# Embedding and expert down projection: three products of 192 columns into one PSUM range instead of one of 384 and one of 192

**Profile.** The page is one execution under the profiler, slowest core; times in us unless marked ns, Lnnn a source line. Parts: engine busy times, 40 slices in busy tenths (PEclk is TensorE's granted clock), DMA queues, the critical chain, the costliest instruction groups (busy, mean ns, idle before and its releaser), DMA issues.

```text
span 396.9 us, 8178 instructions
## 1 busy us (share of the span) xinstructions
PE 328.5 (83%) x2236; PEld 307.5 (77%) x2237; DVE 253.7 (64%) x776; ACT 173.3 (44%) x373; POOL 197.3 (50%) x353
## 2 busy tenths in 40 slices
PE   2839898999989999999999599762149999999981
PEld 2839797989979989899889499562039988888981
DVE  1725577879979979889799763525224555655652
ACT  1702374675755746746637435000024433334430
POOL 2004437558558476486494701300253776676533
PEclk9978888999989989999999655565559999999998
DMA  7732004041150330410200000000111111111000
GB/s 211 184 106 81 27 15 160 2 129 46 29 165 4 87 105 6 132 53 16 70 2 26 1 17 11 2 19 9 39 32 31 32 38 39 28 28 37 19 20 20
DMA packets 16616, 20.62 MB, mean 52 GB/s; under 512 B 7046, under 2 KB 12820, under 8 KB 16396
## 3 DMA queue, kind: packets, MB, share of 16 engines
q1 hardware_dynamic: 12556, 17.15, 15.0%
q0 software_dynamic: 4032, 3.12, 3.4%
HBM read 16.83 MB, written 3.25 MB: 51 GB/s over the span
## 4 chain that ended last, share of the span: by engine, by line
PE 28%; POOL 22%; issue 17%; DVE 14%; DMA 9%; SPq 5%; POOLq 2%; DVEq 1%; ACT 1%; ACTq 0%
DMA hid<-hrow 6%; PE bank L1455 5%; PE bank L1403 4%; POOL rows L426 4%; PE bank L613 3%; SPq L716 2%; PE bank L643 2%; DMA rows<-hid,idg 2%; DVE acc L1245 2%; POOL out L437 2%; POOL rs L833 2%; POOL h L818 2%; POOL h L817 2%; PE bank L1401 2%; PE bank L1521 2%
## 5 line engine op out<-in xcount | busy, mean ns | idle before, releaser
L1403 PE MATMUL bank<-WT,xTh 128*124 128x384 f32 x256 | 82.1, 378 | 0.1
L1401 PE MATMUL bank<-WT,xTl 128*124 128x192 f32 x240 | 62.9, 262 | 0.0
L1403 PEld LDWEIGHTS bank<-WT,xTh 128*124 128x124 f32 x256 | 50.3, 196 | 0.3 <-issue 0.3
L1245 DVE SCALAR_TENSOR_TENSOR acc<-taps,cw,acc 128x240 f32<-128x240 f32 (+2 forms) x96 | 44.7, 466 | 5.5 <-ACT acc L980 5.5
L1401 PEld LDWEIGHTS bank<-WT,xTl 128*124 128x124 f32 x240 | 47.5, 198 | 0.0
L643 PE MATMUL bank<-W2s,hTh 128*124 x108 | 34.2, 365 | 6.3 <-DVE hTl L577 6.3
L1455 PE MATMUL bank<-xnh,WIh 96*128 96x248 f32 x112 | 34.4, 307 | 0.5 <-DVE xnl L1158 0.3
L1455 PE MATMUL bank<-xnh,WIl 96*128 96x248 f32 x112 | 33.5, 299 | 0.0
L1455 PE MATMUL bank<-xnl,WIh 96*128 96x248 f32 x112 | 33.5, 299 | 0.0
L426 POOL DMA_INDIRECT rows<-hid,idg x18 | 25.8, 1435 | 12.2 <-issue 12.2
L437 POOL DMA_INDIRECT out<-res,ids x18 | 24.6, 1369 | 13.6 <-issue 13.6
(11 more groups left out here) (194 smaller groups left out, 887.9 us busy)
## 6 DMA issues: line engine op xcount, KB each, us to landing
xraw<-in_x SPq DMA_DIRECT2D x16, 512.0 KB, 4.9
w1raw<-in_L_ffn_W SPq DMA_DIRECT2D x6, 288.0 KB
w2raw<-in_L_ffn_W SPq DMA_DIRECT2D x6, 288.0 KB, 5.3
wtraw<-in_L_tok_W SPq DMA_DIRECT2D x2, 768.0 KB, 7.1
hid<-hrow SPq DMA_DIRECT2D x16, 94.0 KB
wiraw<-in_L_attn_W_in SPq DMA_DIRECT2D x1, 676.5 KB, 11.7
CT<-BC SPq DMA_DIRECT2D x8, 62.0 KB, 5.5
woraw<-in_L_attn_W_out SPq DMA_DIRECT2D x1, 288.0 KB
```

What stands on the lines that cost most here:

```text
L1245: st.did(ve.scalar_tensor_tensor(a[:, :, back * SB:T], p[:, :, 0:T - back * SB], cw[:, i, TAPS - 1 - back:TAPS - back], a[:, :, back * SB: ...
L1401: te.matmul(bE[0:T, DM:2 * DM], lo[:, t % ST, w], WT[:, t, 0:DM], start=False, stop=False, skip_group_check=True)
L1403: last = te.matmul(bE[0:T, 0:2 * DM], hi[:, t % ST, w], WT[:, t, :], start=(t == 0), stop=(t == PL - 1), skip_group_check=True)
```

**Starting point.**

| | before |
|---|---|
| median of 3 runs | 396.95 us (395.75 to 401.08) |
| profiled execution | 398.61 us, its span in the trace 396.9 us |
| mean granted TensorE clock | 0.872 |
| TensorE matmul busy | 328.5 us (83%) |
| TensorE weight load busy | 307.5 us (77%) |
| VectorE busy | 253.7 us (64%) |
| ScalarE busy | 173.3 us (44%) |
| GpSimd busy | 197.3 us (50%) |

**Task.**

```python
# 1. patch embedding: 31 patches of 16 samples, stride 8, model width 192
patches = x[:, idx, :].transpose(0, 1, 3, 2).reshape(B, n_patches, F * PATCH_LEN)
y = einsum('bnk,dk->bnd', patches, W) + b          # K = 2048, 192 outputs
h = layernorm(y) * gamma + beta
# 2. a Mamba-like block (projection 192 -> 902, short convolution, recurrence, gate, 384 -> 192)
h = h + attn(layernorm(h), ...)
# 3. top-1 mixture of 3 experts, chosen per sequence, on the layer-normed h
h1 = gelu(einsum('bth,ehf->betf', xn, W1) + b1)    # 192 -> 768
y = einsum('betf,efh->beth', h1, W2) + b2          # 768 -> 192
out = einsum('beth,be->bth', y, scores * one_hot(sel))
h = h + out
```

**Patch.** In the embedding and in the down projection, the matmul of 384 columns becomes two of 192 columns with the same weights operand, and all three products of a tap or chunk accumulate in columns 0 to 191 of the bank. The number of matmuls per tap or chunk goes from 2 to 3. On VectorE the add of the two halves is dropped in both places (one of four steps in the embedding; in the tiles `fin` goes from three operations to one). The expert's output bias, times the row's weight, is added to the residual when the gathered rows arrive, by an operation that takes the place of a copy.

```diff
--- before.py
+++ after.py
@@ -347,7 +347,7 @@
         v_fin = sem("v_fin")
 
 
-        EMB, EMB_READ, EMB_STAT = 4, 2, 4
+        EMB, EMB_READ, EMB_STAT = 3, 1, 3
         VLN, VLN_H0, VLN_STAT, VLN_XC = 4, 1, 3, 4
 
         LNP, LNP_RS0, LNP_H0, LNP_RS1, LNP_SKIP = 10, 2, 4, 7, 10
@@ -432,7 +432,7 @@
                     need(pool, c_s[p], 16 * turns(i, p))
                     gp.tensor_copy(ids[:, p:p + 1], idx[:, ds(i, 1)]).then_inc(p_is, 1)
                     pool.wait_ge(p_is, i + 1)
-                    pool.wait_ge(v_fin, 3 * i + 3)
+                    pool.wait_ge(v_fin, i + 1)
                     apart(pool)
                     gp.indirect_dma_start(
                         out=out_rows, out_offset=bass.IndirectOffsetOnAxis(ap=ids[:, p:p + 1], axis=0),
@@ -543,15 +543,12 @@
 
             def fin(i, p):
 
-                st = Steps(dve, v_fin, 3, i)
-                e = dve.value_load(ei[0:1, ds(i, 1)], min_val=0, max_val=NE - 1)
                 dve.wait_ge(t_dn, i + 1)
                 need(dve, c_s[p], 16 * turns(i, p))
-                st.then(ve.tensor_tensor(res[:, p, :], eD[p][0:T, DM:2 * DM], b2c[:, ds(e * DM, DM)],
-                                         ALU.add))
-                st.then(ve.tensor_tensor(res[:, p, :], eD[p][0:T, 0:DM], res[:, p, :], ALU.add))
-                st.did(ve.scalar_tensor_tensor(res[:, p:p + 1, :], res[:, p:p + 1, :], wt[:, ds(i, 1)],
-                                               resid[:, ds(i, 1), :], ALU.mult, ALU.add))
+                ve.scalar_tensor_tensor(res[:, p:p + 1, :],
+                                        eD[p][0:T, 0:DM].rearrange("p (a d) -> p a d", a=1),
+                                        wt[:, ds(i, 1)], resid[:, ds(i, 1), :], ALU.mult, ALU.add)\
+                  .then_inc(v_fin, 1)
 
             def at(s, par):
                 if tile(s + 1):
@@ -566,7 +563,11 @@
                     need(dve, t_b, left_by(i))
                     ve.tensor_scalar(bb[:, p, :], rows[:, p, 0:DM], rows[:, p, DM:DM + 1],
                                      rows[:, p, DM + 1:DM + 2], ALU.subtract, ALU.mult).then_inc(v_b, 1)
-                    ve.tensor_copy(resid[:, ds(i, 1), :], rows[:, p:p + 1, 0:DM]).then_inc(v_b, 1)
+                    e = dve.value_load(ei[0:1, ds(i, 1)], min_val=0, max_val=NE - 1)
+                    ve.scalar_tensor_tensor(resid[:, ds(i, 1), :],
+                                            b2c[:, ds(e * DM, DM)].rearrange("p (a d) -> p a d", a=1),
+                                            wt[:, ds(i, 1)], rows[:, p:p + 1, 0:DM], ALU.mult, ALU.add)\
+                      .then_inc(v_b, 1)
                 if tile(s - 2):
                     fin(s - 2, par)
                 if tile(s - 1):
@@ -631,20 +632,17 @@
                     i, p = s - 2, par
                     e_down = pe.value_load(ei[0:1, ds(i, 1)], min_val=0, max_val=NE - 1)
                     pe.wait_ge(v_hl, 2 * i + 2)
-                    need(pe, v_fin, 3 * (i - 2) + 2)
-                    def rest(c):
-                        te.matmul(eD[p][0:T, DM:2 * DM], hTl[:, p, c * T:(c + 1) * T],
-                                  W2s[:, ds(e_down * FC + c, 1), 0:DM].rearrange("p a d -> p (a d)"),
-                                  start=False, stop=False, skip_group_check=True)
-
+                    need(pe, v_fin, i - 1)
                     for c in range(FC):
-                        if c > 0:
-                            rest(c)
-                        last = te.matmul(eD[p][0:T, 0:2 * DM], hTh[:, p, c * T:(c + 1) * T],
-                                         W2s[:, ds(e_down * FC + c, 1), :].rearrange("p a d -> p (a d)"),
-                                         start=(c == 0), stop=(c == FC - 1), skip_group_check=True)
-                        if c == 0:
-                            rest(c)
+                        row = W2s[:, ds(e_down * FC + c, 1), :]
+                        high = row[:, :, 0:DM].rearrange("p a d -> p (a d)")
+                        rest = row[:, :, DM:2 * DM].rearrange("p a d -> p (a d)")
+                        te.matmul(eD[p][0:T, 0:DM], hTh[:, p, c * T:(c + 1) * T], high,
+                                  start=(c == 0), stop=False)
+                        te.matmul(eD[p][0:T, 0:DM], hTh[:, p, c * T:(c + 1) * T], rest,
+                                  start=False, stop=False)
+                        last = te.matmul(eD[p][0:T, 0:DM], hTl[:, p, c * T:(c + 1) * T], high,
+                                         start=False, stop=(c == FC - 1))
                     last.then_inc(t_dn, 1)
                 if tile(s - 1):
                     i, p = s - 1, (par + 1) % 2
@@ -1082,10 +1080,8 @@
                 if step == 0:
                     dve.wait_ge(t_emb, 2 * q + j + 1)
                     need(dve, p_ln[j], LNP * (q - 1) + LNP_RS0)
-                    st.did(ve.tensor_tensor(emb[:, j, :], bE[0:T, DM:2 * DM], tokb[:, :], ALU.add))
+                    st.did(ve.tensor_tensor(emb[:, j, :], bE[0:T, 0:DM], tokb[:, :], ALU.add))
                 elif step == 1:
-                    st.did(ve.tensor_tensor(emb[:, j, :], bE[0:T, 0:DM], emb[:, j, :], ALU.add))
-                elif step == 2:
                     st.did(ve.bn_stats(st0[:, j, :], emb[:, j, :]))
                 else:
                     apart(dve)
@@ -1306,8 +1302,8 @@
                 for step in range(4):
                     if live(g - 3):
                         mixed_rows(g - 3, step)
-                    if live(g):
-                        embedding(g, 0, step)
+                    if live(g) and step != 2:
+                        embedding(g, 0, min(step, 2))
                 if live(g - 1):
                     low_x(g - 1)
                 if live(g - 2):
@@ -1338,7 +1334,7 @@
                 for step in range(4):
                     if live(g - 1) and 3 * CH + step < SP:
                         softplus(g - 1, 3 * CH + step)
-                    if live(g):
+                    if live(g) and step < 3:
                         embedding(g, 1, step)
                 if live(g - 3):
                     average(g - 3)
@@ -1397,14 +1393,12 @@
                 for t in range(*taps):
 
                     w = slice(t // ST * SB, t // ST * SB + T)
-                    if t > 0:
-                        te.matmul(bE[0:T, DM:2 * DM], lo[:, t % ST, w], WT[:, t, 0:DM],
-                                  start=False, stop=False, skip_group_check=True)
-                    last = te.matmul(bE[0:T, 0:2 * DM], hi[:, t % ST, w], WT[:, t, :],
-                                     start=(t == 0), stop=(t == PL - 1), skip_group_check=True)
-                    if t == 0:
-                        te.matmul(bE[0:T, DM:2 * DM], lo[:, t % ST, w], WT[:, t, 0:DM],
-                                  start=False, stop=False, skip_group_check=True)
+                    te.matmul(bE[0:T, 0:DM], hi[:, t % ST, w], WT[:, t, 0:DM],
+                              start=(t == 0), stop=False)
+                    te.matmul(bE[0:T, 0:DM], hi[:, t % ST, w], WT[:, t, DM:2 * DM],
+                              start=False, stop=False)
+                    last = te.matmul(bE[0:T, 0:DM], lo[:, t % ST, w], WT[:, t, 0:DM],
+                                     start=False, stop=(t == PL - 1))
                 if taps[1] == PL:
                     last.then_inc(t_emb, 1)
```

**Effect.** Change in run time: -1.4%.

The kernel after the change took 390.88 us (median, 389.43 to 395.0), beside 397.69 us for the kernel before in the same comparison: ratio 0.9858, 95% interval 0.9812 to 0.9905, so 1.4% faster. 407 us had been forecast.

What follows compares the result with a forecast made beforehand. TensorE was taken to bound the kernel where the change acts. 397 + 9.0 + 3.8 (third weight loads) - 0.8 (end of chain) - 1.5 (stage-one waits) = 407.5 us; predicted 407 us, range 399 to 415 us.

Steps and rivals of the forecast that it cites:

- Three narrow matmuls are bound by their weight loads: Embedding taps: loads at least 0.107 to 0.11 us apart make a tap about 0.32 us, 0.035 more than before.
- The other way that the forecast had named: Loads hide behind narrow matmuls: tap 0.265 us, 364 save 7 us, end 387 us; faster by over 2% given 0.08.
- Where the change acts, TensorE bounds the kernel: Middle of stage one: TensorE's matmuls busy 143.3 of 150 us, VectorE 129.0, so time between matmul starts counts.
- The third load costs 9.0 us in stage one and 3.8 us in stage two: 256 taps and 108 chunks bound by weight loads: +9.0 us in stage one, +3.8 us in stage two.
- VectorE's adds lie beside TensorE: Dropped 0.37 us adds per half group and tile mostly overlap TensorE: -0.8 us at the end, perhaps -1.5 in stage one.

Runs made afterwards that it cites:

- the tiles' part alone: The change in the expert tiles only (down projection, fin, residual), embedding as in the kernel before, against that kernel: 395.68 us, ratio 0.993.

**Why the prediction was wrong.**

The forecast was 407 us (399 to 415), slower; 390.88 us was measured, 1.4% faster (ratio 0.9858, 0.9812 to 0.9905). **Main cause: TensorE's matmuls did not set the kernel's length alone. In stage one a chain through VectorE and GpSimd was about as long, and in the tiles TensorE waited for VectorE. So the third weight load cost little: alone, in 330 of the 364 places, it gave 398.53 us (ratio 1.0032, +1.3 us, where 12.8 us had been forecast for all). And VectorE's part of the change was worth much: alone, with the low-part products left out of the sum, it gave 389.05 us (ratio 0.9771, -9.1 us, where 2.3 us had been forecast).** Some of that gain came by way of a higher granted clock.

- **Three narrow matmuls are bound by their weight loads, 0.32 us a tap instead of 0.28: right.** After the change a tap takes 0.327 us, with loads 0.109 us apart. The other way that the forecast had named, loads that hide fully and a tap of 0.265 us, ending at 387 us, came near the time but not by its mechanism.
- **"Where the change acts, TensorE bounds the kernel": wrong, the step that failed.** It was read from busy time, 143.3 of 150 us in stage one. But matmuls overlap, so their busy time covers short waits, and an engine can be nearly full beside a chain that is just as long. The chain of waits of the kernel before gave the hint in advance: from 149 to 201 us it holds 36% "issue", then GpSimd's and VectorE's lines, and no matmul among its largest parts, while from 60 to 121 us matmuls lead it. The Trainium skill, Perfetto Trace Analysis, section "Identifying the Most-Contended Engine", holds matmul busy time to be no good measure of how close TensorE is to its roofline and judges it by the share of peak arithmetic that is reached (MFU) and by the share of weight-load busy time. The latter was 134.6 of 150 us here, more than VectorE's 129.0, which points to TensorE as well; it took the chain to tell.
- **The third load costs 9.0 us in stage one and 3.8 us in stage two: its effect on the end was oversized.** The work is there, but it fell into waits. With the third load alone five full bodies of stage one grew by 1.6 us for 6.5 us of added work, and stage two by 1.5 us for 3.9 us, while TensorE's wait for VectorE in the tiles fell from 6.3 to 3.7 us. And with one matmul per tap taken out of the changed kernel, 27.9 us of TensorE time, the kernel took 393.97 us (ratio 0.9913), no less than with it; its five bodies were 2.4 us shorter for 17.4 us less work.
- **VectorE's adds lie beside TensorE, 1.5 us of waits in stage one and 0.8 us at the end: undersized by a factor of four.** 2.3 us were forecast and 9.1 us measured (6.2 to 12.0), on the matmuls of before and with the clock's part in it. The end came as forecast: VectorE's work on the last tile took 0.42 us instead of 1.21. What the sum put at nothing is the tiles' waits: the low part of the hidden rows stood behind three operations on the finished tile in VectorE's order. With one operation there, TensorE's wait fell from 6.3 to 2.3 us, and stage two became 4.1 us shorter. In stage one's five full bodies the gain was only 0.6 us. The link found there is that GpSimd takes the root of the embedding's variance `mv` ahead of `deceye`, which TensorE needs, and GpSimd's wait for `mv` fell from 1.04 to 0.65 us in a body. The rest of the gain lies behind the full bodies: 1.6 us in the last body, where the third load alone had gained 1.4 us too and the cause stays open, and 2.1 us up to the first gather, where the granted clock was 0.57 instead of 0.53 for the same 198 matmuls.
- **The granted clock was left out of the sum.** Per execution, the time at the low level (1.2 of 2.4 GHz) is 2 x (1 - clock) x span. Its mean was 95 us before and 82 us after; 87 us with the third load alone, 84 us with VectorE's part alone, 96 us with the tiles' part alone, and 101 us with one matmul per tap taken out. So more matmul work, or fewer waits, in stage one went with less low clock. The Trainium skill, TensorE: Matmul & The Clock Gate, section "What's actually happening", says that the throttled state is the default and that activity releases it; the 95 and 87 us without and with the third load agree. A fit through these executions, each kernel with a level of its own, gives 0.21 us of span for each us at the low level, so 13 us less are worth some 3 us. At equal low-clock time the fit puts the whole change at -3.3 us, VectorE's part alone at -6.5, the third load alone at +2.3, and one matmul less per tap at -5.6, each to within 1 us. These are estimates from a fit. No experiment held the clock fixed, so how the gain splits between fewer waits and a higher clock stays open; the two go together, as a wait on TensorE also thins its work.

After the change the two chains are still near balance. From 60 to 121 us "issue" and VectorE lead the chain; in the two bodies from 147 to 199 us it is 94% matmuls, TensorE is busy in all of a body's 25.82 us, and with one matmul less per tap such bodies took 26.09 us, with the other chain ending last. That the whole change (ratio 0.9858) gains less than VectorE's part alone (0.9771) fits the 1.7 us that the third load costs in stage two, but the two intervals overlap, and the difference itself is not shown.

**What to carry to other kernels.**

Before pricing added matmuls, read the chain of waits in the very stretch, and in more than one window of it, not only the busy share: an engine 95% busy still took 6.5 us of added work in five bodies for 1.6 us of time. Small operations on a half-idle engine can be worth much where the main engine waits for what stands behind them in that engine's order; two adds of 0.36 us taken from each tile's last step did that here. When two chains are this near to balance, price both sides of a trade, as the shorter chain's gain ends where the other begins, and compare the pieces of two executions of the same code before reading a difference of 1 or 2 us.

**What was not expected of the hardware.**

Fewer matmuls gave a lower granted clock: 0.871 on average with two narrow matmuls per tap, 0.881 in the kernel before beside it, 0.895 with three. In the profiles much of it lies early: the first body had a granted clock of 0.69 and took 27.48 us with two narrow matmuls per tap, against 1.00 and 23.73 us with three. The kernel before had 0.81 there, and the same stage one in another kernel 0.93, so one execution says little. A part of the TensorE time that was saved came back as slower matmuls elsewhere.
